# Attention softmax: all sixteen heads' exponentials by ScalarE out of PSUM, all sums by VectorE

### What does this kernel compute?

```python
q, k, v = split_heads(layernorm(x) @ wq + bq), split_heads(ctx @ wk + bk), split_heads(ctx @ wv + bv)
logits = einsum('bhqd,bhkd->bhqk', q, k) / sqrt(8)
logits = logits + ((1.0 - mask) * -1e9)[:, None]
attn = softmax(logits, axis=-1) * group_prob[:, None]
out = merge_heads(einsum('bhqk,bhkd->bhqd', attn, v)) @ wo + bo
x = x + tanh(g_xattn) * out
# FFN: 32 experts of 64, the top 4 sigmoid gates of each token
x = x + tanh(g_ffn) * moe(layernorm(x), expert_sel, keys, values)
```

### Which lines change?

Before, two halves of the heads went two ways. Now all sixteen heads take the way through ScalarE's bias, none by its accumulator, and VectorE sums both halves. The reader of the logits' banks that TensorE waits for is now the last exponential.

```diff
 # TensorE, logits() of a batch (the waits of the FFN's first group change alike)
-                    after(pe, exp_done[0], t)
-                    after(pe, shifted, t)
+                    after(pe, exp_done[1], t)
 # ScalarE
                     for h in range(4 * r, 4 * r + 4):
                         v = act.activation(soft[:, p, h * KEYS:(h + 1) * KEYS], ps[:, bank_lg[r], ...],
-                                           ACT.Exp, bias=negmax[:, p, h:h + 1], accum_out=sums[:, p, h:h + 1])
+                                           ACT.Exp, bias=negmax[:, p, h:h + 1])
...
+                    after(act, d_done, t - 1)
                     exponentials(0)
                     exponentials(1).then_inc(exp_done[0], 1)
-                    act.wait_ge(shifted, t + 1)
-                    o = soft[:, p, HALF * KEYS:H * KEYS]
-                    act.activation(o, o, ACT.Exp).then_inc(exp_done[1], 1)
+                    exponentials(2)
+                    exponentials(3).then_inc(exp_done[1], 1)
 # VectorE
                 if batch(t - 1):
                     dve.wait_ge(exp_done[1], t)
                     dve.tensor_reduce(sums[:, q, HALF:H], heads_of(soft[:, q, HALF * KEYS:H * KEYS]), AX.X, ALU.add).then_inc(sumb_ready, 1)
+                    dve.wait_ge(suma_ready, t)
                     dve.wait_ge(sumb_ready, t)
-                    dve.wait_ge(exp_done[0], t)
...
                 if batch(t):
-                    for r in range(2):
+                    for r in range(QUADS):
                         dve.wait_ge(lg_done[r], t + 1)
                         dve.tensor_reduce(negmax[:, p, 4 * r:4 * r + 4], ..., AX.X, ALU.max, negate=True).then_inc(max_ready[r], 1)
-                    for r in range(2, 4):
-                        ... (the same, to max_ready[2])
...                                   # wT of batch t - 1
-                if batch(t):
-                    dve.wait_ge(max_ready[2], (t + 1) * 2)
-                    after(dve, w_ready, t - 1)
-                    after(dve, d_done, t - 1)
-                    for r in range(2, 4):
-                        v = dve.tensor_tensor(heads_of(soft[...]), heads_of(ps[:, bank_lg[r], 0:4 * KEYS]),
-                                              negmax[...].broadcast_to([P, 4, KEYS]), ALU.add)
-                    v.then_inc(shifted, 1)
...                                   # vmain and vrem_m of batch t - 1, oT of batch t - 2
+                if batch(t):
+                    dve.wait_ge(exp_done[0], t + 1)
+                    dve.tensor_reduce(sums[:, p, 0:HALF], heads_of(soft[:, p, 0:HALF * KEYS]), AX.X, ALU.add).then_inc(suma_ready, 1)
```

More of the change, by code:

```diff
@@ L176, in build @@
         vremm_ready, vrem_ready = sem("vremm_ready"), sem("vrem_ready")
-        lg_done, max_ready = sems("lg_done", QUADS), sems("max_ready", 3)
-        shifted, exp_done = sem("shifted"), sems("exp_done", 2)
+        lg_done, max_ready = sems("lg_done", QUADS), sems("max_ready", QUADS)
+        exp_done, suma_ready = sems("exp_done", 2), sem("suma_ready")
         sumb_ready, rsum_ready, rexp_ready, w_ready = sem("sumb_ready"), sem("rsum_ready"), sem("rexp_ready"), sem("w_ready")
@@ L485, in select @@
                     pe.wait_ge(sel_split, 2)
-                    pe.wait_ge(shifted, B)
+                    pe.wait_ge(exp_done[1], B)
                 after(pe, gates_copied, i)
@@ L507, in up @@
                     pe.wait_ge(xlo_ready, 1)
-                    pe.wait_ge(shifted, B)
-                    pe.wait_ge(exp_done[0], B)
+                    pe.wait_ge(exp_done[1], B)
                     pe.wait_ge(p_copied, B)
@@ L853, in step @@
                                       probT[:, q, None, :].broadcast_to([P, 4, P]), ALU.mult).then_inc(d_copied, 1)
-                if batch(t):
-                    dve.wait_ge(max_ready[2], (t + 1) * 2)
-                    after(dve, w_ready, t - 1)
-                    after(dve, d_done, t - 1)
-                    for r in range(2, 4):
-                        v = dve.tensor_tensor(heads_of(soft[:, p, 4 * r * KEYS:4 * (r + 1) * KEYS]),
-                                              heads_of(ps[:, bank_lg[r], 0:4 * KEYS]),
-                                              negmax[:, p, 4 * r:4 * r + 4, None].broadcast_to([P, 4, KEYS]), ALU.add)
-                    v.then_inc(shifted, 1)
                 if batch(t - 1):
```

### What does the profiler show before the change?

One profiled execution on the slowest core, in us unless ns is written; L12 is line 12 of the kernel. 1 busy time (PEld: TensorE's weight loads), 2 busy tenths in 40 slices (PEclk: granted clock), 3 DMA queues, 4 the chain that ended last, 5 costly groups with the idle time before them and its releaser, 6 DMA issues.

```text
span 821.2 us, 22651 instructions
## 1 busy us (share of the span) xinstructions
PE 734.4 (89%) x6008; PEld 434.3 (53%) x6008; DVE 614.4 (75%) x1554; ACT 556.4 (68%) x1939; POOL 569.7 (69%) x805
## 2 busy tenths in 40 slices
PE   5848999999789999999966999999999999999997
PEld 4526666666566666666642444444444444444443
DVE  2669999999999898998874666766666667666653
ACT  2557999999889999999942555545555555455543
POOL 0327778777577777777732778877777787777786
PEclk8859999999999999999986999999999999999999
DMA  5631222222122222222108578799887888898874
GB/s 143 207 104 46 65 60 58 64 52 65 41 62 53 65 60 58 65 52 65 49 4 184 137 179 195 183 217 205 190 192 189 187 189 189 204 205 197 193 194 104
DMA packets 71556, 102.02 MB, mean 124 GB/s; under 512 B 18016, under 2 KB 54240, under 8 KB 71008
## 3 DMA queue, kind: packets, MB, share of 16 engines
q1 hardware_dynamic: 70512, 95.74, 48.7%
q10 hardware_dynamic: 1008, 5.85, 2.0%
HBM read 96.31 MB, written 5.24 MB: 124 GB/s over the span
## 4 chain that ended last, share of the span: by engine, by line
PE 41%; DVE 29%; issue 13%; DMA 7%; ACT 4%; SPq 2%; DVEq 2%; POOL 1%; ACTq 0%; POOLq 0%
DVE negmax L840 6%; PE ps L518 5%; PE ps L516 5%; PE ps L517 5%; PE ps L532 4%; PE ps L534 4%; PE ps L533 4%; DMA gates_wide<-gates_dram 4%; DVE wT L852 4%; DVE soft L859 3%; PE ps L446 3%; DVE negmax L845 3%; DMA gates_dram<-gates_all 2%; DVE hid L972 2%; DVE x_all L835 2%
## 5 line engine op out<-in xcount | busy, mean ns | idle before, releaser
L1134 POOL TENSOR_TENSOR hid_lo<-hid,hid_hi 128x512 f16<-128x512 f32 x256 | 292.9, 1158 | 96.9 <-ACT hid_hi L684 77.6
L684 ACT CAST hid_hi<-hid 128x512 f16<-128x512 f32 x256 | 156.5, 616 | 183.3 <-DVE hid L972 178.7
L972 DVE SCALAR_TENSOR_TENSOR hid<-ps,gates_wide 128x512 f32<-128x512 f32 x256 | 174.6, 689 | 119.3 <-PE ps L518 70.0
L610 ACT ACTIVATE soft<-ps,negmax 128x77 f32<-128x77 f32 x512 | 158.2, 335 | 17.9 <-DVE negmax L840 17.7
L1086 POOL TENSOR_TENSOR wmain<-soft,prob_g 128x512 f32<-128x512 f32 x64 | 76.1, 1189 | 98.5 <-PE ps L417 66.5
L610 ACT ACTIVATION_READ_ACCUMULATOR soft<-ps,negmax 128x1 f32 x512 | 110.9, 217 | 0.0
L532 PE MATMUL ps<-hid_hi,values_hi 128*128 128x512 f16 x256 | 97.1, 379 | 1.4 <-POOL hid_lo L1134 1.4
L518 PE MATMUL ps<-x_hi,keys_lo 128*128 128x512 f16 x256 | 98.3, 384 | 0.0
L517 PE MATMUL ps<-x_lo,keys_hi 128*128 128x512 f16 x256 | 98.3, 384 | 0.0
L516 PE MATMUL ps<-x_hi,keys_hi 128*128 128x512 f16 x256 | 98.2, 383 | 0.1
L533 PE MATMUL ps<-hid_hi,values_lo 128*128 128x512 f16 x256 | 97.0, 379 | 0.0
(11 more groups left out here) (132 smaller groups left out, 1538.5 us busy)
## 6 DMA issues: line engine op xcount, KB each, us to landing
gates_wide<-gates_dram SPq DMA_DIRECT2D x256, 256.0 KB, 7.5
mask_in<-in_mask_BxSxS_ik SPq DMA_DIRECT2D x64, 128.0 KB, 2.1
ctxT<-in_ctx SPq DMA_DIRECT2D x64, 102.5 KB, 2.0
probT<-in_fsideT SPq DMA_DIRECT2D x64, 64.0 KB, 1.9
out<-keys_raw SPq DMA_DIRECT2D x16, 256.0 KB, 2.3
x_all<-in_x ACTq DMA_DIRECT2D x2, 1536.0 KB, 6.2
prob_g<-in_fside_BxSxS SPq DMA_DIRECT2D x64, 38.5 KB, 1.8
keys_raw<-in_L_ffn_keys ACTq DMA_DIRECT2D x1, 1024.0 KB, 5.4
```

Source lines behind the costliest of these rows:

```text
L610: v = act.activation(soft[:, p, h * KEYS:(h + 1) * KEYS], ps[:, bank_lg[r], (h - 4 * r) * KEYS:(h - 4 * r + 1) * KEYS], ACT.Exp, bias=negm ...
L684: act.copy(hid_hi[:, f % RING, :], hid[:, f % LAG, :]).then_inc(hhi_ready, 1)
L972: dve.scalar_tensor_tensor(hid[:, f % LAG, :], ps[:, bank_u[f % UP], :], 0.0, gates_wide[:, f, :], ALU.max, ALU.mult).then_inc(hid_ready, 1)
L1134: pool.tensor_tensor(hid_lo[:, f % RING, :], hid[:, f % LAG, :], hid_hi[:, f % RING, :], ALU.subtract).then_inc(hlo_ready, 1)
```

### How fast was the old version?

| | |
|---|---|
| time, median of 3 runs (lowest to highest) | 824.8 us (824.44 to 826.08) |
| the profiled execution's own time, and its span | 823.09 us, 821.2 us |
| busy in the span: TensorE | 734.4 us, 89% |
| VectorE | 614.4 us, 75% |
| ScalarE | 556.4 us, 68% |
| GpSimd | 569.7 us, 69% |
| busy in 250 to 350 us (attention): TensorE, VectorE, ScalarE, GpSimd | 95.2, 90.2, 93.6, 75.5 us |
| granted TensorE clock in that stretch | 1.00 of full speed |

### Did it help?

Run time went up by 1.8%.

The changed kernel takes 839.42 us (median of 4 runs, 835.5 to 840.16) where the kernel before takes 824.62 us (median of 4, 824.1 to 826.08): a ratio of 1.0176, 95% interval 1.0142 to 1.0209. The profiled execution took 839.83 us, its span is 838.0 us. Beside another set of runs of the kernel before (822.46 us) it took 837.74 us, ratio 1.0182 (1.0135 to 1.0228).

What follows compares the result with a forecast made beforehand. It took the order around a ring of VectorE and ScalarE to bound the attention batch (5.76 us); about 0.25 us more over 64 batches is 16 us, FFN untouched, giving 841 us, range 829 to 853.

Steps and rivals of the forecast that it cites:

- An exponential costs 0.20 to 0.22 us once its read is gone: ScalarE, attention stage: sixteen small exponentials from PSUM take 3.3 to 3.6 us per batch, where 3.17 us stood before.
- The shifts' place in VectorE's order becomes a wait: VectorE ahead of vmain: without two shifts of about 0.4 us each, vmain moves only from 255.40 to about 255.2.
- From the end of the exponentials to the next maximum 2.0 us pass as before: Attention batch, from the last exponential on ScalarE to VectorE's next maximum: an unchanged 2.0 us.
- ScalarE's ring: Attention batch from maximum through sixteen exponentials on ScalarE to the next maximum: forecast at 5.9 to 6.2 us.
- VectorE's ring: Attention batch in VectorE's order: new 0.80 us sum behind oT puts the other sum at about 256.8; 6.0 to 6.1 us.
- A batch grows by 0.25 us: Attention stage: about 0.25 us more per batch, 16 us over 64 batches, a little more where early batches do statistics.
- the ends: Ends of the run of 64 attention batches: forecast to grow a little less than 0.25 us per batch.
- The way to a faster kernel: Attention stage: cheaper exponentials, no VectorE wait before vmain; batch about 5.55 us, time about 811 us; chance of faster 0.14.

### Why was the prediction right in the time, and which step missed?

The change was forecast to cost 16 us (824.8 to 841); it measured 839.4 us against 824.6, a ratio of 1.018.

The main cause of the measured outcome is ScalarE's time for the exponentials. Sixteen small ones out of PSUM hold it for 3.32 us per batch; the eight with accumulator reads plus the single large one had held it for 3.07 us. ScalarE stands in a ring (maximum, exponentials, copies of kT and qT for the next logits, residual, next maximum) that sets the steady batch of the changed kernel. The steady batch (mean over batches 33 to 58) grew from 5.73 to 5.91 us and the early one (batches 5 to 26) from 5.73 to 5.95 us; over the 53 batches 4 to 26 and 33 to 62 that is 10.1 to 10.7 us. With two of the sixteen exponentials left out the steady batch fell to 5.66 us and the time to 1.004 of the kernel before; with VectorE's new sum left out instead, the steady batches took the same time as with it.

In the kernel before this ring was not the longest one. The chain that ended last has no exponential there between 60 and 400 us: it runs from VectorE's maxima over its shifts, vmain and oT to TensorE's projections, and from there over kT, qT and the residual to the next maximum. ScalarE waited for TensorE ahead of kT, and 0.22 us of the added load fell into that wait. The growth of 0.18 us, as means of 25 steady batches, is 0.26 us more for the exponentials, 0.22 us less from the start of xn to that of kT (0.62 to 0.40 us), 0.16 us more from the start of qT to the first exponential (1.35 to 1.51 us), and 0.01 us less elsewhere. Of the 0.16 us it is known only that the qT rows are longer (0.36 us before, 0.50 us after) and the residual follows later; why they are is open. That TensorE may write new logits only after the last exponential plays no part: their last matmuls start 0.71 us ahead of the maximum, where before it was 0.32 us.

Point by point:

- *An exponential costs 0.20 to 0.22 us once its read is gone.* Right: 0.2075 us. With the reads put back on eight of the sixteen, and VectorE's new sum left out, the steady batch rose by 0.74 us.
- *The shifts' place in VectorE's order becomes a wait, since vmain cannot go ahead of the head matmuls.* Right: vmain waits 0.48 us in the steady batch read, 44 us in all. VectorE's busy total hardly changed (614.4 to 612.8 us), as forecast.
- *From the end of the exponentials to the next maximum 2.0 us pass as before.* Less: 1.75 us (308.58 to 310.33). The 2.0 us held ScalarE's wait for TensorE's projection ahead of kT, and this wait is gone once VectorE's shifts no longer stand ahead of vmain and oT. ScalarE's ring therefore came out at the low end of the forecast 5.9 to 6.2 us.
- *VectorE's ring gives 6.0 to 6.1 us, with two sums in a row.* This is the step that failed. The order was right, the size was not. With two exponentials fewer, VectorE's ring stands free of ScalarE, and the steady batch is 5.66 us. The forecast's own terms do not add up either: it put the second sum at 256.8, 4.31 us behind the maximum, and with the 1.97 us from there to the next maximum in the kernel before (256.28 to 258.25) that makes 6.28 us; 6.0 to 6.1 us leave 1.7 to 1.8 us for this stretch, and no row gives that. In the run with two exponentials fewer the second sum stands 4.12 us behind the maximum and the next maximum 1.54 us behind that sum (means of 25 steady batches): the stretch of before held waits, 0.41 us of them ahead of the residual, which a late sum uses up. In the early batches, with one statistic more, VectorE's ring is 5.86 us, still below ScalarE's.
- *A batch grows by 0.25 us, a little more early, a little less at the ends; 16 us in all.* The steady growth was 0.18 us and the early one 0.22 us, which makes 10.1 to 10.7 us. The ends, forecast to give less, gave more: the first four batches 3.8 and 4.7 us, the middle stretch 3.2 and 1.0 us in two profiles. The total hit by luck, as the two errors cancelled: too much growth per batch, too little at the ends.
- *The way to a faster kernel: exponentials cheaper than 0.20 us and VectorE never waiting ahead of vmain.* Neither came about; vmain waited 0.48 us even in the run that took 810.4 us with the sum and two exponentials left out.

What the first four batches lose is only partly explained. There VectorE's new sum stands directly ahead of one-off work for the weight scales, and GpSimd's wait for these scales is 3.98 to 3.99 us in the four profiles with the sum and 3.27 to 3.29 us in the four without it, that of the kernel before among them. So 0.7 us of that wait goes with the sum. Those batches took 42.0 to 44.1 us with the sum and 38.7 to 41.6 us without it. That points to the sum for the rest too, but with a spread nearly as wide as the difference it is not shown. The middle stretch took 41.7 to 46.0 us over all profiles, longest without the sum, and no cause was tried for it.

The two halves of the change show why neither reading of one engine alone would do. With the sums moved to VectorE alone the kernel took 839.7 us; with the exponentials moved to ScalarE alone, 872.75 us; together 837.7 to 839.4 us. (The halves are single runs; beside them the kernel before took 821.4 and 822.5 us.) Their costs of 18 and 50 us do not add up, as each half relieves the engine that the other one loads: in the first, ScalarE's busy time fell to 72.4 of 90 us and VectorE's rose to 87.8, in the second VectorE waited 1.38 us for ScalarE in each batch.

The Trainium skill ("Perfetto Trace Analysis", section "Identifying the Most-Contended Engine") has the bottleneck found by occupancy and improved first. For the changed kernel the runs agree, since only relief of ScalarE helped at first. For the kernel before, the most occupied of these two was ScalarE as well (84.3 against VectorE's 81.2 of 90 us), and yet the sums moved off it onto VectorE cost 18 us: its lead was smaller than what was moved, and the longest ring ran over VectorE's order, with ScalarE waiting in it. With two exponentials left out ScalarE was still the busier one (83.7 against 80.4 of 90 us), though VectorE's order then set the batch.

### What carries over to other kernels?

Where two engines are in one ring and nearly equally full, moving work between them is judged by both rings: work out each one's batch time separately, and the longer one is the forecast. See first which ring sets the batch before, by the chain that ended last: here it held no exponential, so part of what was added to ScalarE fell into a wait. A stretch taken from the trace of before holds waits; take the sum of the issue intervals there, not the distance, when the new order will arrive late. And splitting one wide ScalarE instruction (from SBUF) into eight narrow ones (from PSUM) cost 8 x 0.2075 = 1.66 us here in place of 0.63 us, which dropping eight accumulator reads (0.78 us) did not pay for.

### What did the runs show of the hardware?

- A ScalarE exponential over 128x77 from PSUM has a duration of 0.32 to 0.37 us in the rows, but the next one starts after 0.2075 us; the accumulator read behind one, 0.2 us long in the rows, lengthens that interval by 0.10 us only (0.305 us per pair, eight pairs in 2.44 us).
- The rows' mean duration of that exponential rose from 335 ns in the kernel before to 373 ns in the changed one, where sixteen of them start 207.5 ns apart; for instructions in a row the distance of their starts is the cost, not their duration. The copies behind them have longer rows too (wT 577 to 689 ns) at the same distance to the next start (0.46 us).
- One exponential over 128x616 from SBUF held ScalarE for 0.63 us (255.51 to 256.14), with 0.73 us as its duration. The Trainium skill ("VectorE: DVE Perf Modes", the same section as above) has 224 cycles plus the elements for SBUF to SBUF, an estimate of 0.70 us: near the duration, above the interval, and the measurement decides.
